# Expert weights gathered in halves, casts in two-row pieces, and first loads placed anew in an eight-core attention and expert kernel

## Chip, cores and metric

The kernel runs on all 8 cores of one Trainium2 chip. Each core computes one of eight batch elements with the same program; nothing passes between cores. The metric is the device time of the slowest core in microseconds.

## What is computed

The reference is one layer: layer normalisation with a modulation computed from `c`, gated linear attention, a second layer normalisation, and a mixture of experts in which each token goes to its two best of eight experts.

```python
h = _layernorm(x) * (1 + ca) + sa
x = x + ga * _L0_attn_ref(h, Wq, Wk, Wv, Wg, Wgk1, Wgk2, bgk2, Wout, rms_w)
h = _layernorm(x) * (1 + cb) + sb
# _L0_ffn_ref, N = 2048 tokens a core:
logits = xf @ router_w.T            # 8 experts
top_v, top_i = top_k(softmax(logits), 2)   # renormalised to gate
for e in range(8):
    hh = gelu(xf @ w1r[:, e, :])    # 1024 -> 2048
    out = out + gate[:, e:e + 1] * (hh @ w2r[e])   # 2048 -> 1024
x = x + gb * out
```

## The kernel before

Names of the engines: PE is TensorE, DVE is VectorE, ACT is ScalarE, POOL is GpSimd, SP is SyncE. R, SA, SB, O and T are PSUM banks.

**Attention stage.** The 2048 tokens are worked through in 16 blocks of 128. In iteration i POOL adds the residual of block i - 1, loads a piece of the modulation, issues cast pieces and scatters a finished block. A finished row (normalised, bf16, with token number and gates, 2064 B) goes to the DRAM table `xrows`, once for each of its two experts, at a position that DVE computes (`posi`). `scatter_rows(c)` (line 484) issues two indirect DMAs for block c.

**Casts.** Experts 1 to 6 are stored as f32. While the attention stage runs, `precast` copies all of their w1 and half of their w2 to bf16 tables in DRAM (`w1b`, `w2b`): 72 pieces of 128 rows of 2048 elements, so 512 KB of bf16 each, DRAM to DRAM. Three go out first, then six per iteration from i = 3 on; the last iteration, i = 14, has the three that remain. The other half of w2 is cast on its way into SBUF, from `w2m`.

**Expert stage.** 39 slots of 128 rows each. There are two queues of slots: queue 0 uses SBUF tiles `wqk` (w1) and `wv` (w2), queue 1 uses `wg` and `wo`; queue 0 begins with expert 0 and goes up, queue 1 begins with expert 7 and goes down. Slots 0, 1 and 2 are queue 0's, then they alternate. A weight matrix is 4 MB in bf16 and has four quarters (1 MB) with a semaphore each. PE's order per slot: the four first products of the next slot (line 1137, 8 matmuls each, one quarter of w1 each), with hidden and row transposes between them, then the second product of this slot (line 1160, 32 matmuls, a quarter of w2 per 8). `first_w1(q, js)` and `first_w2(q, js)` load the quarters of experts 0 and 7 directly (lines 445 and 451).

**Reload.** After each product of slot s POOL issues an indirect gather of the same quarter for the next slot of that queue (`next_w1`, `next_w2`; lines 530 and 537). Its index list holds row numbers beyond the bound when the expert stays the same, and then no row is read, but the DMA is issued and counts up its semaphore all the same. DVE computes the lists (`widx`, `widx2`) once, after the last block's positions. POOL's order in iteration s: row gather of slot s + 5, `next_w1(s + 1)`, `next_w2(s)`, then the accumulating scatter of slot s into y (line 598), which waits for the scatter before. All of these, and the casts and first loads, go through POOL's one DMA queue, q0; loads of x and stores of y go through SP's.

**Between the stages** POOL issues, in this order: `first_w1(0)` and two pieces of `first_w2(0)` in iteration 14, scatters 12, 13, 14, `first_w2(0,(2,))`, scatter 15; it waits for all scatters, then `gather_rows(0)`, waits for DVE's tables, `gather_rows(1)` to `(4)`, `first_w1(1,(0,))`, `next_w1(0)`, `first_w2(0,(3,))`, `first_w1(1,(1,))`, and then enters the loop over slots, in whose first three rounds the rest of expert 7 follows. `gather_rows(0)` needs only a small index of its own (`gidx0`).

DVE waits, before it writes `posi` of block c, for scatters of its parity:

```python
if c > 3:
    ve.wait_ge(d_sc[c % 2], 32 * (c // 2 - 1))
```

Of the kernel before, what the change touches and what calls it, by code (L numbers as in the profile page):

```python
# [52 lines left out]

MIDDLE = (1, 6, 2, 5, 3, 4)

SEQ = slot_order()
# [6 lines left out]
def build_program():  # L63
# [24 lines left out]
    rows_d = nc.dram_tensor("xrows", [NE * CAP, ROW // 2], I32).ap()  # L88
    w1g_d = w1b_d.rearrange("(r c) n -> r (c n)", c=2)
    w2g_d = w2b_d.rearrange("(r c) n -> r (c n)", c=2)  # L90
    w2f_d = w2m_d.rearrange("(r c) n -> r (c n)", c=2)

    with contextlib.ExitStack() as st:
# [112 lines left out]
        val, pad = tab("val", 40), tab("pad", 40)  # L206
        gidx, widx = tab("gidx", 40, I32), tab("widx", 160, I32)
        wof2, widx2 = tab("wof2", 40), tab("widx2", 80, I32)
        gate, geq, sidx = tab("gate", 4), tab("geq", 4), tab("sidx", 4, I32)
# [146 lines left out]
        with nc.Block() as block:  # L356
# [46 lines left out]
            def _(g):  # L403
# [38 lines left out]
                def first_w1(q, js=range(4)):  # L442
                    for j in js:
                        r0 = 7168 * q + j * 256
                        g.dma_start(out=w1q[q][:, j * 4096:(j + 1) * 4096].rearrange("p (c n) -> p c n", c=2),
                                    in_=w1_d[r0:r0 + 256, :].rearrange("(p c) n -> p c n", c=2)).then_inc(d_w1[q][j], 16)

                def first_w2(q, js=range(4)):
                    for j in js:
                        r0 = 1024 * q + j * 256  # L450
                        g.dma_start(out=w2q[q][:, j * 4096:(j + 1) * 4096].rearrange("p (c n) -> p c n", c=2),
                                    in_=w2_d[r0:r0 + 256, :].rearrange("(p c) n -> p c n", c=2)).then_inc(d_w2[q][j], 16)

                def precast(n0, n1):
                    for n in range(n0, min(n1, 72)):
                        e = MIDDLE[n // 12]
                        m = n % 12
                        if m < 8:
                            r0, r1 = e * 1024 + m * 128, (e - 1) * 1024 + m * 128
                            g.dma_start(out=w1b_d[r1:r1 + 128, :],  # L460
                                        in_=w1_d[r0:r0 + 128, :]).then_inc(d_pre[e], 16)
                        else:
                            r0, r1 = (e - 1) * 1024 + (m - 8) * 128, (e - 1) * 512 + (m - 8) * 128
                            g.dma_start(out=w2b_d[r1:r1 + 128, :],
                                        in_=w2m_d[r0:r0 + 128, :]).then_inc(d_pre[e], 16)

# [22 lines left out]
                for i in range(3, 15):  # L489
                    O, Rr = i - 1, i - 2  # L490
                    g.wait_ge(d_x[O % 4], 16 * xslot_loads(O))
                    residual(O, 0)
                    residual(O, 1)
                    if i < 11:
                        gb_piece(i - 3)
                    if i == 3:
                        scatter_rows(0)
                    elif i == 12:
                        g.wait_ge(t_rk, 9)
                        g.memset(gbz, 0.0).then_inc(p_z, 1)  # L500
# [12 lines left out]

                rows_end = g.to_reg(NE * CAP - 1)
                weights_end = g.to_reg(3071)
                halves_end = g.to_reg(1535)

# [9 lines left out]

                def gather_w1(s, j):
                    c = 4 * ORDER[s] + j
                    g.indirect_dma_start(  # L530
                        out=w1q[QUEUE[s]][:, j * 4096:(j + 1) * 4096], out_offset=None, in_=w1g_d,
                        in_offset=bass.IndirectOffsetOnAxis(widx[:, c:c + 1], 0),
                        bounds_check=weights_end, oob_is_err=False).then_inc(d_w1[QUEUE[s]][j], 16)

                def gather_w2(s, j):
                    c = 2 * ORDER[s] + j if j < 2 else 4 * ORDER[s] + j
                    g.indirect_dma_start(
                        out=w2q[QUEUE[s]][:, j * 4096:(j + 1) * 4096], out_offset=None,
                        in_=w2g_d if j < 2 else w2f_d,
                        in_offset=bass.IndirectOffsetOnAxis((widx2 if j < 2 else widx)[:, c:c + 1], 0),  # L540
                        bounds_check=halves_end if j < 2 else weights_end, oob_is_err=False).then_inc(d_w2[QUEUE[s]][j], 16)
# [64 lines left out]
            def _(pe):  # L606
# [540 lines left out]
                def second_product(s):  # L1147
# [292 lines left out]
            def _(ve):  # L1440
# [462 lines left out]
                def v3(a, m):  # L1903
                    return a.rearrange("p (a b) -> p a b", b=m)
# [46 lines left out]
                chained(ve.tensor_tensor(out=chg, in0=chg, in1=okb, op=ALU.mult))  # L1951
                ve.tensor_scalar(out=wof, in0=es, scalar1=512.0, scalar2=float(BIG - 512),
                                 op0=ALU.mult, op1=ALU.add)
# [3 lines left out]
                ve.tensor_tensor(out=v3(widx, 4), in0=b3(wof, 4), in1=b2(wbase, 40),  # L1957
                                 op=ALU.add).then_inc(v_tab, 1)

                chained(ve.tensor_scalar(out=wof2, in0=es, scalar1=256.0, scalar2=float(BIG - 256),  # L1960
                                         op0=ALU.mult, op1=ALU.add))
                chained(ve.scalar_tensor_tensor(out=wof2, in0=chg, scalar=-float(BIG), in1=wof2,
                                                op0=ALU.mult, op1=ALU.add))
                ve.tensor_tensor(out=v3(widx2, 2), in0=b3(wof2, 2), in1=b2(wbase[:, 0:2], 40),
                                 op=ALU.add).then_inc(v_tab, 1)

# [142 lines left out]
```

## Time and profile before

| | us |
|---|---|
| median of the three runs shown | 1499.12 |
| the three runs | 1499.12, 1572.77, 1414.78 |
| the profiled execution | 1414.78 |
| its slowest core's span (core 1) | 1413.2 |
| all cores' spans | 1356.0 to 1413.2 |
| PE busy on core 1 | 1252.7 (89%) |
| POOL busy on core 1 | 529.2 (37%) |
| bytes moved by core 1's DMA | 201.61 MB, 143 GB/s |

The page is of one execution on its slowest core. Times count from the first instruction. Matmul ends are modelled, so a busy PE need not be a fast one; its granted clock is listed by stretch. The DMA share is the mean busy share of the core's 16 DMA engines and can go a little over 1, because a packet is counted where it starts. "issue" is idle time that nothing in the profile explains. A row names its releaser by the semaphore event that came last, which need not be the one waited for.

### The profile page before, as it was taken

The numbers are of one execution on the slowest core, as the hardware profiler recorded it, in microseconds if no ns is written. First come the engines' busy times: TensorE is split into PE (matmuls) and PEld (weight loads), VectorE is DVE, ScalarE is ACT, GpSimd is POOL, SyncE is SP. The second block draws the span as 40 slices with busy tenths as digits, with TensorE's granted clock in tenths as the row PEclk, the third lists the DMA queues.
The fourth block names the chain that finished last, engine by engine and source line by source line (L and its number), as shares of the span: only waits on it lengthen the run. The fifth ranks groups of instructions, "written<-read, shape, count | busy, mean of one in ns | idle before, by whom it ended". The sixth has DMA issues, their size and how long they took to land.

```text
span 1413.2 us, 23525 instructions; the slowest of 8 cores (1356.0 to 1413.2 us)
## 1 busy us (share of the span) xinstructions
PE 1252.7 (89%) x7553; PEld 612.7 (43%) x7553; DVE 664.7 (47%) x1727; ACT 438.0 (31%) x876; POOL 529.2 (37%) x566
## 2 busy tenths in 40 slices
PE   1789897999999999999937999998999999989996
PEld 1334443444444444444413445443444444444443
DVE  1422665666677676666673333332333333232331
ACT  1244525555556555555411111111111111111110
POOL 3000002222111222221114666656666665666651
PEclk9999999999999999999967999999999999999998
DMA  9998898787898888696996967973887269723742
GB/s 169 181 174 139 145 160 130 115 128 125 123 135 129 118 133 130 111 160 105 145 177 126 168 112 220 237 153 46 243 224 159 46 163 275 165 39 54 223 77 45
DMA packets 70950, 201.61 MB, mean 143 GB/s; under 512 B 40844, under 2 KB 41228, under 8 KB 58416
## 3 DMA queue, kind: packets, MB, share of 16 engines
q0 software_dynamic: 64640, 180.27, 71.2%
q1 hardware_dynamic: 6192, 19.83, 4.5%
q8 instruction: 66, 1.08, 0.3%
q14 instruction: 52, 0.43, 0.1%
HBM read 576.74 MB, written 76.09 MB: 462 GB/s over the span
## 4 chain that ended last, share of the span: by engine, by line
PE 72%; DVE 8%; DMA 8%; issue 7%; ACT 3%; POOL 1%; DVEq 1%; another core or an unknown queue 0%; ACTq 0%; POOLq 0%
PE R L1137 19%; PE R L644 15%; PE SA L1160 9%; PE SB L1160 9%; PE R L710 7%; PE T L609 4%; PE O L609 2%; DMA mst<-wmod 2%; DVE U L1480 1%; DMA wo<-WoutT 1%; DVE sg L1490 1%; PE O L660 1%; DMA xrows<-row,posi 1%; DVE kd L1663 1%; DMA wqk<-w1b,widx 1%
## 5 line engine op out<-in xcount | busy, mean ns | idle before, releaser
L1436 ACT ACTIVATE he<-R 128x512 bf16<-128x512 f32 x156 | 91.1, 597 | 566.0 <-PE R L1137 320.1
L1137 PE MATMUL R<-wqk,hT 128*128 128x512 bf16 x672 | 165.8, 388 | 13.1 <-issue 7.5
L484 POOL DMA_INDIRECT xrows<-row,posi x28 | 28.9, 1032 | 357.8 <-DVE posi L1645 314.5
L1137 PE MATMUL R<-wg,hT 128*128 128x512 bf16 x576 | 141.4, 388 | 5.2 <-issue 5.2
L2014 DVE SCALAR_TENSOR_TENSOR yb<-SA,gate,gbc 128x512 f32<-128x512 f32 x39 | 29.3, 751 | 235.9 <-PE SB L1160 173.8
L1505 DVE TENSOR_SCALAR hT<-T,modc 128x128 bf16<-128x128 bf16 x416 | 109.5, 335 | 63.1 <-PE T L609 46.9
L1160 PE MATMUL SA<-wv,heT 128*128 128x512 bf16 x336 | 128.8, 383 | 3.6 <-issue 2.0
L1160 PE MATMUL SB<-wv,heT 128*128 128x512 bf16 x336 | 128.6, 383 | 0.9 <-issue 0.7
L2007 DVE COPY heT<-O 128x1024 bf16<-128x1024 bf16 x78 | 53.2, 689 | 151.8 <-remote 113.2
L1160 PE MATMUL SA<-wo,heT 128*128 128x512 bf16 x288 | 110.2, 383 | 2.2 <-DMA wo<-w2t 2.2
L1160 PE MATMUL SB<-wo,heT 128*128 128x512 bf16 x288 | 110.2, 383 | 0.0
L710 PE MATMUL R<-wo,ogT 128*128 128x512 bf16 x448 | 105.8, 385 | 1.2 <-DMA wo<-WoutT 1.2
L1137 PEld LDWEIGHTS R<-wqk,hT 128*128 128x128 bf16 x672 | 63.7, 99 | 87.0 <-issue 27.3
L530 POOL DMA_INDIRECT wqk<-w1b,widx x80 | 79.4, 993 | 50.0 <-issue 19.0
L644 PE MATMUL R<-wv,hT 128*128 128x512 bf16 x416 | 96.3, 379 | 0.2 <-DVE kd L1663 0.2
L644 PE MATMUL R<-wg,hT 128*128 128x512 bf16 x416 | 96.3, 379 | 0.0
L644 PE MATMUL R<-wqk,hT 128*128 128x512 bf16 x400 | 91.1, 380 | 0.0
L598 POOL DMA_INDIRECT y<-yb,sidx x39 | 63.1, 1617 | 63.1 <-DVE yb L2014 22.1
L1137 PEld LDWEIGHTS R<-wg,hT 128*128 128x128 bf16 x576 | 54.8, 99 | 65.0 <-issue 12.9
L530 POOL DMA_INDIRECT wg<-w1b,widx x68 | 67.4, 992 | 40.7 <-remote 15.7
L1269 ACT ACTIVATE Sb<-U,ebl 128x512 bf16<-128x512 f32 x120 | 77.2, 712 | 1.5 <-DVE U L1476 1.3
L710 PEld LDWEIGHTS R<-wo,ogT 128*128 128x128 bf16 x448 | 41.6, 99 | 52.2 <-issue 9.0
(370 smaller groups left out, 1987.1 us busy)
## 6 DMA issues: line engine op xcount, KB each, us to landing
w1b<-w1t POOLq DMA_DIRECT2D x48, 512.0 KB, 23.6
w2b<-w2m POOLq DMA_DIRECT2D x24, 512.0 KB, 18.7
xring<-x SPq DMA_DIRECT2D x19, 512.0 KB
y<-xring SPq DMA_DIRECT2D x16, 512.0 KB, 6.1
mst<-wmod POOLq DMA_DIRECT2D x8, 768.0 KB, 16.8
mst<-wmod POOLq DMA_DIRECT2D x8, 512.0 KB, 21.3
wqk<-WqkT POOLq DMA_DIRECT2D x4, 1024.0 KB, 46.0
wv<-WvT POOLq DMA_DIRECT2D x4, 1024.0 KB, 70.5
```

What stands on the lines that cost most here:

```text
L530: g.indirect_dma_start(out=w1q[QUEUE[s]][:, j * 4096:(j + 1) * 4096], out_offset=None, in_=w1g_d, in_offset=bass.IndirectOffsetOnAxis(widx ...
L598: g.indirect_dma_start(out=y_d, out_offset=bass.IndirectOffsetOnAxis(sidx[:, s % 4:s % 4 + 1], 0), in_=yb[s % 4], in_offset=None, compute_ ...
L609: mm = pe.transpose(dst[:, k * 128:(k + 1) * 128], src[:, (k0 + k) * 128:(k0 + k + 1) * 128], identb)
L644: mm = pe.matmul(bank, h[:, k * 128:(k + 1) * 128], w[:, w0:w0 + 512], start=(k == 0), stop=(k == 7))
L710: mm = pe.matmul(bank, og[k // 8][:, k % 8 * 128:(k % 8 + 1) * 128], wo[:, w0:w0 + 512], start=(k == 0), stop=(k == 15))
L1137: mm = pe.matmul(R[(4 * s + j) % 3], hT2[s % 2][:, k * 128:(k + 1) * 128], w1q[q][:, w0:w0 + 512], start=(k == 0), stop=(k == 7))
L1160: mm = pe.matmul(Y2[hf], heT[:, f * 128:(f + 1) * 128], w2q[q][:, w0:w0 + 512], start=(f == 0), stop=(f == 15))
L1269: act.activation(out=Sb[:, kb * 512:(kb + 1) * 512], in_=U[:, kb * 512:(kb + 1) * 512], func=AF.Copy, scale=ebl[:, G % 4 * 8 + kb:G % 4 * ...
L1436: act.activation(out=he[s % 2][:, j * 512:(j + 1) * 512], in_=R[(4 * s + j) % 3], func=AF.Gelu).then_inc(a_he, 1)
L1505: mm = ve.tensor_scalar(out=dst[:, k * 128:(k + 1) * 128], in0=src[:, k * 128:(k + 1) * 128], scalar1=col(c_scale, k), scalar2=col(c_bias, ...
L2007: ve.tensor_copy(out=heT[:, u * 1024:(u + 1) * 1024], in_=Th2[u]).then_inc(v_heT, 1)
L2014: ve.scalar_tensor_tensor(out=yb[s % 4][:, hf * 512:(hf + 1) * 512], in0=Y2[hf], scalar=gate[:, s % 4:s % 4 + 1], in1=gbc[:, hf * 512:(hf ...
```

## The change

Four things, some with a new layout of the weights made on the host:

- Gathers: a matrix is reloaded in two halves of 2 MB, each with a DRAM row of 16 KB per partition (w2's second half: 32 KB of f32), instead of four quarters. A half is issued when both of its quarters are used up, and PE waits for it whole. First loads stay in quarters. The index lists are half as long.
- Casts: a piece still has 128 rows, but its access pattern goes over pairs of rows, 16 groups of 4 pairs. Iterations get 6 or 7 pieces (`CAST_END`), and iteration 14 gets none.
- `first_w2(0,(2,))` stands ahead of scatter 14 instead of behind it; `first_w2(0,(3,))` directly behind `gather_rows(0)`; `first_w1(1,(0,))` between row gathers 2 and 3.
- The host arranges w1 and w2 so that two neighbouring quarters share a DRAM row.

```diff
+CAST_END = (3, 9, 15, 21, 28, 34, 41, 47, 54, 60, 66, 72, 72)
...
-    w1g_d = w1b_d.rearrange("(r c) n -> r (c n)", c=2)
+    w1g_d = w1b_d.rearrange("(r c) n -> r (c n)", c=4)
...
                 def first_w1(q, js=range(4)):
                     for j in js:
-                        r0 = 7168 * q + j * 256
+                        r0, c0 = 7168 * q + j // 2 * 512, j % 2 * 2
+                        rows4 = w1_d[r0:r0 + 512, :].rearrange("(p c) n -> p c n", c=4)
                         g.dma_start(out=w1q[q][:, j * 4096:(j + 1) * 4096].rearrange("p (c n) -> p c n", c=2),
-                                    in_=w1_d[r0:r0 + 256, :].rearrange("(p c) n -> p c n", c=2)).then_inc(d_w1[q][j], 16)
+                                    in_=rows4[:, c0:c0 + 2, :]).then_inc(d_w1[q][j], 16)
...
+                def row_pairs(w, r):
+                    return w[r:r + 128, :].rearrange("(a b c) n -> b a (c n)", b=16, c=2)
...
-                            g.dma_start(out=w1b_d[r1:r1 + 128, :],
-                                        in_=w1_d[r0:r0 + 128, :]).then_inc(d_pre[e], 16)
+                            g.dma_start(out=row_pairs(w1b_d, r1), in_=row_pairs(w1_d, r0)).then_inc(d_pre[e], 16)
...
-                    precast(3 + (i - 3) * 6, 9 + (i - 3) * 6)
+                    precast(CAST_END[i - 3], CAST_END[i - 2])
...
                 scatter_rows(13)
+                first_w2(0, (2,))
                 scatter_rows(14)
-                first_w2(0, (2,))
                 scatter_rows(15)
...
-                def gather_w1(s, j):
-                    c = 4 * ORDER[s] + j
+                def gather_w1(s, u):
+                    c = 2 * ORDER[s] + u
                     g.indirect_dma_start(
-                        out=w1q[QUEUE[s]][:, j * 4096:(j + 1) * 4096], out_offset=None, in_=w1g_d,
+                        out=w1q[QUEUE[s]][:, u * 8192:(u + 1) * 8192], out_offset=None, in_=w1g_d,
...
-                    for j in range(4):
-                        g.wait_ge(t_w1, 4 * s + j + 1)
-                        gather_w1(n, j)
+                    for u in range(2):
+                        g.wait_ge(t_w1, 4 * s + 2 * u + 2)
+                        gather_w1(n, u)
...
-                    for j in range(4):
-                        g.wait_ge(t_w2, 4 * s + j + 1)
-                        gather_w2(n, j)
+                    for u in range(2):
+                        g.wait_ge(t_w2, 4 * s + 2 * u + 2)
+                        gather_w2(n, u)
...
                 gather_rows(0)
+                first_w2(0, (3,))
                 g.wait_ge(v_tab, 1)
                 gather_rows(1)
                 gather_rows(2)
+                g.wait_ge(t_g, 64)
+                first_w1(1, (0,))
                 gather_rows(3)
                 gather_rows(4)
-                g.wait_ge(t_g, 64)
-                first_w1(1, (0,))
                 next_w1(0)
-                first_w2(0, (3,))
                 first_w1(1, (1,))
...
                     q = QUEUE[s]
-                    pe.wait_ge(d_w1[q][j], 16 * (TURN[s] + 1))
+                    if TURN[s] == 0 or j % 2 == 0:
+                        pe.wait_ge(d_w1[q][j], 16 * (TURN[s] + 1))
...
-                        if f % 4 == 0:
+                        if f % (4 if TURN[s] == 0 else 8) == 0:
                             pe.wait_ge(d_w2[q][f // 4], 16 * (TURN[s] + 1))
```

## Rows read from the trace of the kernel before

**Rows 1.** The list of cores: span and mean granted clock of TensorE.
```profile
core 0: 1383.3 us, clock 0.974
core 1: 1413.2 us, clock 0.965
...
core 4: 1356.0 us, clock 0.979
```

**Rows 2.** Busy us (PE, PEld, DVE, ACT, POOL), clock, DMA share, GB/s; cores 1, 4.
```profile
760.00:1413.00 653.00, 609.00 (x3405) 297.00 (x3403) 207.81 (x576) 89.91 (x154) 395.03 (x376) 0.97 0.65 146
...
760.00:1356.00 596.00, 578.08 (x3304) 290.93 (x3366) 206.09 (x563) 90.36 (x152) 390.55 (x370) 0.99 0.67 146
```

**Rows 3.** Groups of instructions: busy us, mean ns, then idle before and its releasers.
```profile
L1137 PE MATMUL R<-wqk,hT 128*128 128x512 bf16 x672 | 165.8, 388 | 13.1 <-issue 7.5 <-DVE hT L1505 3.3 <-DMA wqk<-w1b,widx 2.0
L1137 PE MATMUL R<-wg,hT 128*128 128x512 bf16 x576 | 141.4, 388 | 5.2 <-issue 5.2
L1160 PE MATMUL SA<-wv,heT 128*128 128x512 bf16 x336 | 128.8, 383 | 3.6 <-issue 2.0 <-DVE heT L2007 1.5
...
L1160 PE MATMUL SA<-wo,heT 128*128 128x512 bf16 x288 | 110.2, 383 | 2.2 <-DMA wo<-w2t 2.2
```

**Rows 4.** The chain of waits: start us, us, what; 733 to 831 us.
```profile
733.44 10.76 DMA xrows<-rowl,posi
...
745.46 3.35 DMA rg<-xrows,gidx
...
752.42 9.50 PE R L1137 x32
...
764.94 1.90 PE R L1137 x8
...
767.82 13.80 DMA wqk<-w1b,widx
...
815.08 13.17 DMA wo<-w2t
...
831.34 2.36 PE R L1137 x8
```

**Rows 5.** The same by stretch, core 1, columns as in rows 2.
```profile
300.00:400.00 100.00, 97.07 (x596) 46.54 (x594) 68.96 (x169) 53.94 (x114) 24.21 (x33) 1.00 0.81 125
...
670.00:675.00 5.00, 5.00 (x25) 2.29 (x24) 4.13 (x7) 3.60 (x8) 0.00 (x0) 1.00 0.91 105
...
700.00:715.00 15.00, 14.25 (x81) 6.80 (x80) 12.26 (x27) 2.19 (x9) 1.12 (x1) 1.00 1.03 165
...
860.00:865.00 5.00, 5.00 (x31) 2.52 (x30) 1.41 (x2) 0.60 (x1) 3.08 (x4) 1.00 1.00 401
```

**Rows 6.** Timeline of POOL: start us, us, instruction, idle before it; core 1.
```profile
625.94 2.54 POOL L460 DMA_DIRECT2D w1b<-w1t  x5
...
665.27 1.58 POOL L464 DMA_DIRECT2D w2b<-w2m  x3
675.42 2.36 POOL L445 DMA_DIRECT2D wqk<-w1t  x4 [8.57 <-PE R L644]
...
727.46 0.59 POOL L451 DMA_DIRECT2D wv<-w2t  x1
...
763.68 0.60 POOL L451 DMA_DIRECT2D wv<-w2t  x1
...
856.91 0.99 POOL L530 DMA_INDIRECT wqk<-w1b,widx  x1 [0.27 <-issue]
```

**Rows 7.** Timeline of DVE around the index tables, core 1.
```profile
731.26 0.17 DVE L1645 CAST posi<-sm 128x2 int32<-128x2 f32 x1 [0.17 <-DMA xrows<-row,posi]
...
750.06 2.11 DVE L1505 TENSOR_SCALAR hT<-T,modc 128x128 bf16<-128x128 bf16 x8 [6.75 <-PE T L609]
```

**Rows 8.** The chain of waits, two slots later on.
```profile
862.27 1.73 PE R L1137 x8
...
877.42 1.73 PE R L1137 x8
```

More of the change, by code:

```diff
@@ L88, in build_program @@
     rows_d = nc.dram_tensor("xrows", [NE * CAP, ROW // 2], I32).ap()
-    w1g_d = w1b_d.rearrange("(r c) n -> r (c n)", c=2)
-    w2g_d = w2b_d.rearrange("(r c) n -> r (c n)", c=2)
-    w2f_d = w2m_d.rearrange("(r c) n -> r (c n)", c=2)
+    w1g_d = w1b_d.rearrange("(r c) n -> r (c n)", c=4)
+    w2g_d = w2b_d.rearrange("(r c) n -> r (c n)", c=4)
+    w2f_d = w2m_d.rearrange("(r c) n -> r (c n)", c=4)
     with contextlib.ExitStack() as st:
@@ L206, in build_program @@
         val, pad = tab("val", 40), tab("pad", 40)
-        gidx, widx = tab("gidx", 40, I32), tab("widx", 160, I32)
-        wof2, widx2 = tab("wof2", 40), tab("widx2", 80, I32)
+        gidx, widx = tab("gidx", 40, I32), tab("widx", 80, I32)
+        wof2, widx2 = tab("wof2", 40), tab("widx2", 40, I32)
         gate, geq, sidx = tab("gate", 4), tab("geq", 4), tab("sidx", 4, I32)
@@ L459, in precast @@
                             r0, r1 = e * 1024 + m * 128, (e - 1) * 1024 + m * 128
-                            g.dma_start(out=w1b_d[r1:r1 + 128, :],
-                                        in_=w1_d[r0:r0 + 128, :]).then_inc(d_pre[e], 16)
+                            g.dma_start(out=row_pairs(w1b_d, r1), in_=row_pairs(w1_d, r0)).then_inc(d_pre[e], 16)
                         else:
                             r0, r1 = (e - 1) * 1024 + (m - 8) * 128, (e - 1) * 512 + (m - 8) * 128
-                            g.dma_start(out=w2b_d[r1:r1 + 128, :],
-                                        in_=w2m_d[r0:r0 + 128, :]).then_inc(d_pre[e], 16)
+                            g.dma_start(out=row_pairs(w2b_d, r1), in_=row_pairs(w2m_d, r0)).then_inc(d_pre[e], 16)
                 def residual(c, hf):
@@ L508, in _ @@
                 scatter_rows(13)
+                first_w2(0, (2,))
                 scatter_rows(14)
-                first_w2(0, (2,))
                 scatter_rows(15)
                 rows_end = g.to_reg(NE * CAP - 1)
-                weights_end = g.to_reg(3071)
-                halves_end = g.to_reg(1535)
+                weights_end = g.to_reg(1535)
+                halves_end = g.to_reg(767)
                 def gather_rows(s):
@@ L526, in gather_rows, with gather_w2 @@
                         bounds_check=rows_end, oob_is_err=False).then_inc(d_row[s % NRG], 16)
-                def gather_w1(s, j):
-                    c = 4 * ORDER[s] + j
+                def gather_w1(s, u):
+                    c = 2 * ORDER[s] + u
                     g.indirect_dma_start(
-                        out=w1q[QUEUE[s]][:, j * 4096:(j + 1) * 4096], out_offset=None, in_=w1g_d,
+                        out=w1q[QUEUE[s]][:, u * 8192:(u + 1) * 8192], out_offset=None, in_=w1g_d,
                         in_offset=bass.IndirectOffsetOnAxis(widx[:, c:c + 1], 0),
-                        bounds_check=weights_end, oob_is_err=False).then_inc(d_w1[QUEUE[s]][j], 16)
-                def gather_w2(s, j):
-                    c = 2 * ORDER[s] + j if j < 2 else 4 * ORDER[s] + j
+                        bounds_check=weights_end, oob_is_err=False).then_inc(d_w1[QUEUE[s]][2 * u], 16)
+                def gather_w2(s, u):
+                    c = ORDER[s] if u == 0 else 2 * ORDER[s] + 1
                     g.indirect_dma_start(
[L538 to L541, printed above, removed]
+                        out=w2q[QUEUE[s]][:, u * 8192:(u + 1) * 8192], out_offset=None,
+                        in_=w2g_d if u == 0 else w2f_d,
+                        in_offset=bass.IndirectOffsetOnAxis((widx2 if u == 0 else widx)[:, c:c + 1], 0),
+                        bounds_check=halves_end if u == 0 else weights_end,
+                        oob_is_err=False).then_inc(d_w2[QUEUE[s]][2 * u], 16)
                 def next_w1(s):
@@ L1951, in _ @@
                 chained(ve.tensor_tensor(out=chg, in0=chg, in1=okb, op=ALU.mult))
-                ve.tensor_scalar(out=wof, in0=es, scalar1=512.0, scalar2=float(BIG - 512),
+                ve.tensor_scalar(out=wof, in0=es, scalar1=256.0, scalar2=float(BIG - 256),
                                  op0=ALU.mult, op1=ALU.add)
@@ L1956, in _ @@
                                                 op0=ALU.mult, op1=ALU.add))
-                ve.tensor_tensor(out=v3(widx, 4), in0=b3(wof, 4), in1=b2(wbase, 40),
+                ve.tensor_tensor(out=v3(widx, 2), in0=b3(wof, 2), in1=b2(wbase[:, 0:2], 40),
                                  op=ALU.add).then_inc(v_tab, 1)
-                chained(ve.tensor_scalar(out=wof2, in0=es, scalar1=256.0, scalar2=float(BIG - 256),
+                chained(ve.tensor_scalar(out=wof2, in0=es, scalar1=128.0, scalar2=ptb,
                                          op0=ALU.mult, op1=ALU.add))
@@ L1963, in _ @@
                                                 op0=ALU.mult, op1=ALU.add))
-                ve.tensor_tensor(out=v3(widx2, 2), in0=b3(wof2, 2), in1=b2(wbase[:, 0:2], 40),
-                                 op=ALU.add).then_inc(v_tab, 1)
+                ve.tensor_single_scalar(out=widx2, in_=wof2, scalar=float(BIG - 128),
+                                        op=ALU.add).then_inc(v_tab, 1)
                 def slot_columns(s):
@@ L2052 @@
     routerT = cc(router_w.T.reshape(8, 128, 8).transpose(1, 0, 2).reshape(128, 64))
-    w1t = cc(w1.reshape(8, 128, 8, 4, 512).transpose(2, 3, 1, 0, 4).reshape(8192, 2048))
-    w2r = w2.reshape(8, 4, 4, 128, 1024).transpose(0, 1, 3, 2, 4).reshape(8192, 2048)
+    w1t = cc(w1.reshape(8, 128, 8, 2, 2, 512).transpose(2, 3, 1, 4, 0, 5).reshape(8192, 2048))
+    w2r = w2.reshape(8, 2, 2, 4, 128, 1024).transpose(0, 1, 4, 2, 3, 5).reshape(8192, 2048)
     w2t = cc(np.concatenate([w2r[0:1024], w2r[7168:8192]], axis=0))
```

5 lines of the change are left out of this document (3 added, 2 removed).

## Prediction

> **What bounds the kernel now.** I read the list of cores first, because the time is that of the slowest. The eight cores run the same program in 1356.0 (core 4) to 1413.2 us (core 1) [rows 1]. The slowest is core 1, so the sum is made on it. The profiled execution took 1414.78 us, 1.6 us more than core 1's span. It is also the shortest of the three runs shown. Their median, 1499.12 us, lies 84 us higher. That spread belongs to one unchanged program and is no term of the sum, which is made against 1414.78; a time measured on executions like the longer two would lie above mine by as much.
>
> Then the busy times by stretch. From 760 us on, core 1's PE is busy 609 of 653 us; core 4 does the same slots in 596 us with 578 busy [rows 2]. So the expert slots (half the time) are bound by PE, and core 1 loses up to 57 us there against core 4. Which line waits for which weights is in the groups of instructions: over all 39 slots, first products waited 2.0 us for `wqk<-w1b,widx`, second products 2.2 us for `wo<-w2t`, and the other two groups waited for no DMA [rows 3]. A gather that nobody waits for is not worth making cheaper. What the change can win lies where PE stands still, between the two stages.
>
> That place is read from the chain of waits [rows 4]. The last scatter is issued at 733.44 and lands 10.76 us later. The first row gather (745.46) takes 3.35, and the first product begins at 752.42. PE idles nearly all of this time. A row gather of the same 0.26 MB takes 3.35 us with its latency, so some 7 us of the 10.76 is queueing. The DMA rings explain it: between 700 and 715 us their share is 1.03 at 165 GB/s [rows 5]. At that rate 1 MB (one quarter of an expert matrix, in bf16) takes 6.35 us. A cast piece of 512 KB goes at 105 GB/s (the stretch 670 to 675), so 5.0 us.
>
> **Part 1: no casts in the last iteration.** Three pieces issued at 665.27 are gone [rows 6], 3 x 5.0 = 15 us of DMA. They start about 2 us after issue and end near 682. `first_w1(0)` is issued at 675.42 (it waits for PE) and could start near 677.5. So the queue behind it is 4.5 us shorter, not 15: the other 10 us ran in a gap that stays empty. From there on the rings are full, and first loads, scatters, the third `first_w2` piece and scatter 15 all move by 4.5 us. Scatter 15 still goes out at 733.44. The chain names DMA for the step before, and the timeline shows DVE's `posi` cast released by a scatter [rows 7], but line 1645 for block 15 asks only for 192 counts, the scatters up to block 11. The 0.17 us idle is the ordinary distance of chained DVE instructions, so nothing is won there. Bounds: below, 0 if the rings have slack that I do not see. Above, 6.75 us: DVE stood idle that long before it moved the first tile of columns [rows 7], and its index tables end there. I take **-4.5 us**.
>
> **Part 2: the third piece ahead of scatter 14.** It was issued at 727.46, between scatters 14 and 15 [rows 6]. It lay ahead of scatter 15 before and lies there after, so with a full queue the landing of 15 does not move. Scatter 14 lands later, but is waited for together with 15. **0**.
>
> **Part 3: the fourth piece right behind `gather_rows(0)`.** It came at 763.68, now some 22 us earlier; row gathers 1 and 2 queue behind it, then `first_w1(1,(0,))`, then row gathers 3 and 4, then the semaphores of slot 1's weight gathers. These skip every row, since the expert is the same, but their counts pass through the same rings. Counted from the issue of `gather_rows(0)`: 3.35 + 6.35 + 2 x 1.3 + 6.35 + 2 x 1.3 = 21.3 us. PE wants slot 1's first product 764.94 - 745.46 = 19.5 us after that issue [rows 4]. A new wait of about 2 us. Behind PE then stand hidden transposes and slot 0's second product, and ACT and DVE wait for them. Bounds: 0 if the loads overlap better, 3 if 1 MB takes 6.9 us (the two loads in the 13.80 us row). **+2.0 us**, and half of the clock's price below, **+1.0**.
>
> What this piece leaves is a shorter queue. At 767.82 slot 2's gather took 13.80 us because two pieces (763.68 and the next) were ahead of it; with one ahead it lands in time. **-2.0 us**, the whole wait [rows 3, 4]. Every later piece of expert 7 also finds the queue 6.35 us shorter, and is paced by PE's progress instead. The last one is issued at 815.08 and took 13.17 us, 2.2 us too late. With nothing in front of it 1 MB needs about 8.4. So **-2.2 us**. Behind this stall PE ran slowly: from 828.25 (815.08 + 13.17) to 831.34 it did 8 matmuls that take 1.73 us at full clock [rows 8], and the next eight took 2.36 [rows 4]. That is 1.4 + 0.6, less some 0.2 of latency: 1.8 us at the lower of the clock's two levels (1.2 GHz for 2.4). **-1.8 us**. If the piece gains nothing these two are 0.
>
> **Part 4: gathers in halves.** Per slot POOL issues 4 gathers fewer, about 5 us of its time at 0.99 + 0.27 each [rows 6], off the path: PE sets the pace. The cost would be a late reload, because a half is issued only when its second quarter is free and must land whole before its first. Take the change of expert: the last quarter of w1 goes out at 856.91 [rows 6], data move at 401 GB/s in 860 to 865 [rows 5], so 4 MB take some 13 us, and the slot that needs them begins at 877.42; one slot is 15.15 us [rows 8]. The new first half has 10 us to spare where a quarter costs 2.2. For w2 the second half is released when its second product ends (32 matmuls, 6.9 us) and needed in the middle of the second product two slots on, so 2 x 15.15 - 6.9 + 3.5 = 26.9 us later; its 2 MB cast from f32 need 12.7 us. **0**; with the cover gone, each half costs 2.2 us per change. PE's dropped waits and the smaller tables: 0, DVE waits for rows anyway.
>
> The Trainium skill (DMA: Bandwidth & Descriptors, Anatomy of one DMA) gives each DMA of this kind about 2.0 us of fixed cost beside its bytes. By it 28 real gathers fewer would free an estimated 56 us of transfer. The row at 401 GB/s [rows 5] shows quarters already overlapping, and nobody waits for them, so the sum would be the same by row, and 56 us lower only if they ran one by one on the path.
>
> **Part 5: casts of two rows, 6 or 7 per iteration.** An iteration lasts 39.3 us (625.94 to 665.27) [rows 6], and DMA's share in this stage is 0.81 [rows 5], so 7.5 us are free. A seventh piece takes 5.0. The price of a two-row piece is unknown: 3.2 us if it runs at the 165 GB/s of the loads, 5.0 if as before. Either is hidden. **0**.
>
> Sum: -4.5 + 2.0 + 1.0 - 2.0 - 2.2 - 1.8 = -7.5, so 1414.8 - 7.5 = **1407.3 us**. With the bounds: -6.75 + 0 - 6.0 gives 1402, and 0 + 3 + 1.8 gives 1420.
>
> **Rivals.**
> - *The change moves nothing* (1415): the queue's 4.5 us are eaten by the later row gathers, and the stalls at slots 2 and 3 only shift. For it: one added megabyte at the very start. Against it: the two stalls have their cause in the queue. 0.15.
> - *The die's stalls shrink* (1386). Core 1 loses 57 us against core 4 on the same program [rows 2]; much is put to "issue". Should half as many descriptors and skipped rows halve that, 28 us go. Against it: core 4 has the same descriptors and hardly any loss. 0.12.
> - *The casts spill over* (slower, 1442). If a two-row piece costs over 6.2 us (7.5 us free over 6.2 pieces), each iteration hands work on. At 7 us, 66 pieces x 2 us less 11 x 7.5 free is 50 us, of which some 15 fit into the gap before 675: scatter 15 is late by 35, less the 7.5 won. It decides from about 6.8 us on. Against it: no row comes near such a price. 0.06.
> - *Reloads come late* (1430): a half that lands behind its need stalls PE 2.2 us and drops the clock for 1.8, at some six changes of expert. Against it: the 10 us of slack. 0.05. The Trainium skill (DMA: Bandwidth & Descriptors, Queues, rings and completion order) says that a DMA engine drains a whole packet before it turns to another queue; by that, larger rows could also hold up other traffic. No row here shows such a hold-up.
>
> **How the numbers follow.** The sum's own case has 0.62. The range holds it and most of the others, and the spread among cores with one program, 30 us between cores 0 and 1 of one die [rows 1]: 1384 to 1440. Over 2% faster (under 1386.5) takes half of the second rival and a lucky slowest core: 0.10. Over 2% slower (above 1443) takes the two last rivals and an unlucky core: 0.09. Within 2%, about what a measurement of this kernel can tell from no change: 0.81.
>
> **What would show it.** Part 1: the last scatter's landing drops from 10.76 to 6 or 7 us, and the first product starts near 748. Part 3: a new DMA wait before slot 1's first product, none at slot 2, none for `wo<-w2t`. Part 4: 4 weight gathers per slot, still no DMA wait in the four groups of first and second products. Part 5: no casts after 665 and share near 0.9 before. I am wrong if the first product does not move, if a wait for `wqk` or `wo` appears at the changes of expert, or if PE's "issue" time changes by tens of microseconds.

## The result and the profile after

The changed kernel takes 1365.9 us (median of 12 executions, 1363.3 the fastest) where the kernel before, run beside it, takes 1419.4 (14 executions): a ratio of 0.9689, interval 0.9663 to 0.9714. That is 3.1% faster and outside the range on record. Now and then an execution of either kernel is disturbed, one die at a lower clock and some per cent longer; the ratios and the means over cores here leave those out, while a median is that of all executions.

The profiled execution took 1363.83 us. Its list of cores, for those of [rows 1] and the slowest:

```profile
core 0: 1357.7 us, clock 0.973
core 1: 1356.3 us, clock 0.976
...
core 4: 1357.6 us, clock 0.975
core 5: 1362.2 us, clock 0.974
```

Core 4, the fastest before, gained nothing (1356.0 to 1357.6). Core 1, the slowest, lost 57 us, and core 0 lost 26. Most of the gain is the disappearance of a difference between the dies: the mean span of cores 0 to 3 falls from 1398.6 to 1358.0 us, that of cores 4 to 7 from 1366.5 to 1360.1. From slowest to slowest the span falls by 51.0 us (1413.2 to 1362.2). The first product moves from 752.42 to 741.18, 11.2 us, and what follows it shrinks from 660.8 to 621.0, 39.8 us. So most of it is won in the expert slots, where the sum had put little.

Busy time from the first product to the end, columns as in [rows 2]; core 1, before and after:

```profile
752.42:1413.20 660.78, 616.58 (x3428) 299.90 (x3428) 210.78 (x592) 91.11 (x156) 396.81 (x377) 0.97 0.65 147
```

```profile
738.98:1356.30 617.32, 597.61 (x3428) 297.25 (x3428) 212.97 (x592) 93.14 (x156) 250.36 (x229) 0.99 0.67 157
```

Both rows hold the same 3428 matmuls. PE stood idle for 44.2 us before and for 19.7 after, and it was busy for 616.6 and 597.6. So of the 57 us that core 1 lost, 13.4 are the earlier first product, 24.5 are less standing still, and 19.0 are matmuls that took less time. The granted clock, 0.97 of 661 us and 0.99 of 617, puts some 14 of these 19 down to the clock; that is an estimate, as the rows have two digits. POOL's busy time went from 397 to 250 us, with 229 instructions for 377.

Who PE waited for between 800 and 1300 us, on core 1 (us in total, times, longest). Before:

```profile
PE R L1137 <- issue: 10.4, 17, 1.4
PE T L609 <- issue: 9.6, 15, 1.4
PE SA L1160 <- DMA wo<-w2t: 2.2, 1, 2.2
```

After:

```profile
PE SA L1166 <- DMA wo<-w2m,widx: 3.2, 1, 3.2
PE SA L1166 <- DMA wo<-w2t: 1.7, 1, 1.7
PE SA L1166 <- DMA wv<-w2m,widx: 1.2, 1, 1.2
PE R L1143 <- DMA wqk<-w1b,widx: 0.6, 1, 0.6
```

The 32 "issue" waits of these two lines are gone. Waits for DMAs of half a matrix, 5.0 us in all, are new on this core. What such an "issue" wait looked like is in the timeline of PE of the kernel before, core 1:

```profile
914.11 0.38 PE L1137 MATMUL R<-wqk,hT 128*128 128x512 bf16 x1 [0.26 <-issue]
914.86 0.38 PE L1137 MATMUL R<-wqk,hT 128*128 128x512 bf16 x1 [0.37 <-issue]
915.57 0.38 PE L1137 MATMUL R<-wqk,hT 128*128 128x512 bf16 x1 [0.33 <-issue]
...
918.49 0.37 PE L609 MATMUL T<-consb,rg 128*128 128x128 bf16 x2 [0.47 <-issue]
```

These matmuls belong to a group of eight whose only wait stands ahead of the first. They start 0.71 or 0.75 us apart, or twice that; a full row of eight takes 1.73 [rows 8], 0.22 each. I call such a cluster a stop. Behind it PE runs slowly, as the stretches of the same core show (the last three numbers are clock, DMA share and GB/s):

```profile
915.00:920.00 5.00, 2.38 (x12) 1.06 (x11) 0.57 (x1) 1.16 (x3) 2.00 (x2) 0.78 1.00 276
920.00:925.00 5.00, 5.00 (x14) 1.78 (x13) 3.25 (x13) 1.12 (x3) 2.85 (x3) 0.54 0.08 15
```

PE had been idle for more than half of 915 to 920. In the next 5 us it was granted 0.54, close to the lower of its levels (1.2 GHz for 2.4). A stop is paid for twice, by the pause and by the lower clock behind it.

The groups of instructions that answer to [rows 3], on core 5:

```profile
L1143 PE MATMUL R<-wqk,hT 128*128 128x512 bf16 x672 | 161.1, 384 | 5.0 <-DMA wqk<-w1b,widx 2.5 <-DVE hT L1511 2.5
L1143 PE MATMUL R<-wg,hT 128*128 128x512 bf16 x576 | 136.1, 379 | 0.0
...
L1166 PE MATMUL SA<-wv,heT 128*128 128x512 bf16 x336 | 127.3, 379 | 1.8 <-DVE heT L2013 1.5 <-DMA wv<-w2m,widx 0.2
...
L1166 PE MATMUL SA<-wo,heT 128*128 128x512 bf16 x288 | 110.4, 383 | 7.5 <-DMA wo<-w2m,widx 5.3 <-DMA wo<-w2t 2.2
```

No group has "issue" any more. The chain of waits of the same core, beside [rows 4]:

```profile
727.70 5.23 DMA xrows<-rowl,posi
...
741.18 4.99 PE R L1143 x16
...
746.92 7.17 DMA wqk<-w1b,widx
...
754.33 3.50 PE R L1143 x8
...
803.33 13.75 DMA wo<-w2t
...
819.11 1.73 PE R L1143 x8
```

The last scatter lands after 5.23 us instead of the 10.76 of core 1 before. There is a new wait at slot 1 (746.92), none at slot 2, and the one for `wo<-w2t` at slot 3 is still there.

### The profile page after: what moved, and what is told of

Read it like the earlier page. It is cut to its first block, busy times and chain, and to the rows that moved or that the text cites. A ratio compares the mean times of both kernels' runs of the same rounds, so it can differ in the third digit from the quotient of the medians.

```text
span 1362.2 us, 23081 instructions; the slowest of 8 cores (1356.0 to 1362.2 us)
## 1 busy us (share of the span) xinstructions
PE 1233.9 (91%) x7553; PEld 610.2 (45%) x7553; DVE 667.1 (49%) x1727; ACT 440.5 (32%) x876; POOL 384.0 (28%) x418
## 3 DMA queue, kind: packets, MB, share of 16 engines
q8 instruction: 66, 1.08, 0.3%
## 4 chain that ended last, share of the span: by engine, by line
PE 74%; DVE 9%; DMA 8%; issue 5%; ACT 3%; DVEq 1%; POOL 1%; ACTq 0%; another core or an unknown queue 0%; POOLq 0%
PE R L1143 18%; PE R L649 16%; PE SA L1166 9%; PE SB L1166 9%; PE R L715 7%; PE T L614 4%; PE O L614 2%; DMA wo<-w2m,widx 2%; DMA mst<-wmod 2%; DVE U L1486 1%; DVE sg L1496 1%; DMA xrows<-row,posi 1%; PE O L665 1%; DVE kd L1669 1%; DMA wo<-w2t 1%
## 5 line engine op out<-in xcount | busy, mean ns | idle before, releaser
L1143 PE MATMUL R<-wqk,hT 128*128 128x512 bf16 x672 | 161.1, 384 | 5.0 <-DMA wqk<-w1b,widx 2.5
L1143 PE MATMUL R<-wg,hT 128*128 128x512 bf16 x576 | 136.1, 379 | 0.0
L1143 PEld LDWEIGHTS R<-wqk,hT 128*128 128x128 bf16 x672 | 63.7, 99 | 73.1 <-issue 10.0
L649 PE MATMUL R<-wg,hT 128*128 128x512 bf16 x416 | 96.3, 379 | 0.0
L649 PE MATMUL R<-wqk,hT 128*128 128x512 bf16 x400 | 91.5, 382 | 0.0
L1486 DVE SCALAR_TENSOR_TENSOR U<-U,ebl,SA 128x512 f32<-128x512 f32 x56 | 41.8, 747 | 38.6 <-PE SB L675 36.1
L649 PEld LDWEIGHTS R<-wqk,hT 128*128 128x128 bf16 x400 | 38.5, 98 | 49.2 <-issue 5.9
```

The lines of the kernel that those rows point to most:

```text
L649: mm = pe.matmul(bank, h[:, k * 128:(k + 1) * 128], w[:, w0:w0 + 512], start=(k == 0), stop=(k == 7))
L1486: ve.scalar_tensor_tensor(out=blk, in0=blk, scalar=ebl[:, e0:e0 + 1], in1=banks[j], op0=ALU.mult, op1=ALU.add).then_inc(v_U, 1)
```

## Experiments

**Theory.** Something that the weight gathers bring with them makes PE stop on one die; halving their number all but ends it. **Rivals.** (a) The casts' new shape, schedule and places won the time. (b) PE's own waits at each quarter caused the stops. If the gathers are the cause, it may be (c) the 128 skipped rows of each, (d) any DMA on POOL, or (e) POOL's busy time alone. In the kernel before, the long die was cores 0 to 3 on some chips and 4 to 7 on others; on the chips of the runs with eight direct DMAs, memsets, old cast shape, old places and the repetition it was 0 to 3, on those of all others 4 to 7. For each run the core shown is one of the die that was long on its chip.

**Only the halves.** The kernel before, with halves, their layout and PE's halved waits; the casts' shape and schedule and all places are the old ones. Part of its difference to the changed kernel (the moves of the first loads are left out):

```diff
-g.dma_start(out=row_pairs(w1b_d, r1), in_=row_pairs(w1_d, r0)).then_inc(d_pre[e], 16)
+g.dma_start(out=w1b_d[r1:r1 + 128, :],
+            in_=w1_d[r0:r0 + 128, :]).then_inc(d_pre[e], 16)
...
-precast(CAST_END[i - 3], CAST_END[i - 2])
+precast(3 + (i - 3) * 6, 9 + (i - 3) * 6)
```

> The kernel before with the gathers in halves and their layout and waits, but the casts, their schedule and the first loads as before. Theory A (PE's short stops in the expert slots of cores 0 to 3 come from the number of weight gathers POOL issues there, rows skipped or not): the stops go, cores 0 to 3 come down to within 10 us of cores 4 to 7, ratio to before 0.970 to 0.978, since only the 4 to 6 us of the earlier start are missing. Theory B (the stops come from how the casts or first loads are placed): cores 0 to 3 stay at 1385 to 1415 us, ratio 0.99 to 1.00.

**Only casts and places.** The kernel before, gathers in quarters, with the two-row pieces, `CAST_END` and the new places of the first loads.

> The kernel before with casts in two-row pieces on the new schedule and the three first loads placed anew, gathers in quarters as before. Theory A: the start of the slots moves by 4 to 9 us, the stops of cores 0 to 3 stay, ratio 0.990 to 0.997. Theory B: the stops go and the ratio is that of the whole change, 0.97.

Measured: halves alone 1375.0 us, ratio 0.9711 (0.9689 to 0.9733); casts and places alone 1408.6 us, ratio 0.9935 (0.9912 to 0.9959). The same stretch, core 5, of the first and then of the second:

```profile
800.00:1300.00 500.00, 487.97 (x2809) 242.91 (x2808) 171.79 (x473) 75.58 (x127) 212.12 (x193) 0.99 0.66 155
```

```profile
800.00:1300.00 500.00, 468.55 (x2606) 227.04 (x2605) 159.41 (x447) 68.56 (x118) 314.02 (x298) 0.97 0.67 151
```

And what PE waited for there in the second:

```profile
PE T L611 <- issue: 7.7, 13, 1.2
PE R L1139 <- issue: 7.6, 13, 1.2
PE SA L1162 <- issue: 6.2, 6, 1.9
```

The halves bring nearly the whole gain and end the stops: 3.6 us of "issue" remain in this stretch, against 24.2 with quarters. Casts and places bring 0.65% and leave the stops. Rival (a) holds only for that small part.

**PE's waits back.** The changed kernel, in which PE again waits at every quarter (on its half's semaphore).

```diff
-if TURN[s] == 0 or j % 2 == 0:
-    pe.wait_ge(d_w1[q][j], 16 * (TURN[s] + 1))
+u = j if TURN[s] == 0 else j - j % 2
+pe.wait_ge(d_w1[q][u], 16 * (TURN[s] + 1))
```

> The changed kernel with PE's waits for every quarter put back, on the half's semaphore, so they are met at once; PE has as many instructions as before. Theory C: the stops of cores 0 to 3 come back, ratio 0.98 to 1.00. Theory A: nothing changes, ratio 0.967 to 0.972.

Measured: 1369.4 us, ratio 0.9661 (0.9634 to 0.9689). On core 5 PE has 4.4 us of "issue" between 800 and 1300, about as with halves alone. Rival (b) falls.

**Four skipped gathers more.** The changed kernel with four more indirect gathers per slot. All of their rows lie beyond the bound, so nothing is read and the output stays. With them POOL issues as many indirect DMAs per slot as before the change.

```diff
+g.indirect_dma_start(
+    out=nil[:, k * 512:(k + 1) * 512], out_offset=None, in_=nil_src,
+    in_offset=bass.IndirectOffsetOnAxis(nidx, 0),
+    bounds_check=nil_end, oob_is_err=False).then_inc(d_nil[s % 2], 16)
```

> The changed kernel with four more indirect gathers per slot whose indices all lie out of bounds, so that POOL again issues as many as before and as many skipped rows pass the rings; nobody on PE waits for them. Its PE instructions and real gathers are those of the changed kernel. Theory A: the stops come back on cores 0 to 3, by half or more: ratio to before 0.98 to 1.00. Theory C (PE's own instruction stream, which has some 150 waits fewer, or the larger rows make the difference): no stops, ratio 0.967 to 0.972.

Measured: 1416.7 us, without an interval, beside 1415.9 for the kernel before; its cores 4 to 7 took 1394, 1415, 1386 and 1414 us, its cores 0 to 3 at most 1365. The time is back to that of the kernel before, with all else of the change in place. The 1416.7 us are those of a single execution. In the profile, which is of another one (1442.0 us), all four cores of this die have "issue" waits between 800 and 1300 and the other four have none.

**The same with 16 rows.** `nil[0:16, ...]` and `nidx[0:16, :]`: an eighth of the skipped rows.

> The changed kernel with four more indirect gathers per slot, all out of bounds, as before, but of 16 rows each instead of 128: POOL issues as many DMAs as with 128 rows, while an eighth of the skipped rows pass the rings. Theory A1 (it is the issuing itself that stops PE): the stops come back as with 128 rows, the slower die's cores at 1385 to 1440 us, time 1400 or more. Theory A2 (it is the skipped rows, one tiny packet and one descriptor each): time within 10 us of the changed kernel, 1365 to 1375.

Measured: 1420.1 and 1431.2 us, without an interval, beside 1418.1. The stretch on core 5:

```profile
800.00:1300.00 500.00, 463.21 (x2563) 222.71 (x2562) 156.57 (x435) 68.30 (x116) 301.46 (x294) 0.97 0.64 151
```

And what PE waited for in it:

```profile
PE R L1166 <- issue: 9.7, 18, 1.3
PE T L637 <- issue: 9.0, 12, 1.7
PE SB L1189 <- issue: 5.8, 9, 1.1
PE SA L1189 <- issue: 5.5, 11, 1.2
```

As many stops with an eighth of the rows: rival (c) falls. What counts here is the number of indirect DMAs and not the rows that they skip.

**Four direct DMAs more.** In the place of each skipped gather a plain DMA of 128 pieces of 64 bytes, issued by POOL:

```diff
+g.dma_start(out=nil[:, k * 512:k * 512 + 32], in_=consb_d[:, 0:32]).then_inc(d_nil[s % 2], 16)
```

> The changed kernel with four more direct DMAs per slot of 128 rows of 64 bytes each, issued by POOL in the places of the extra gathers. Theory A1: POOL's issue of them costs PE about as much, if a little less since a direct DMA keeps POOL 0.6 us and not 1.0: 1390 or more. Theory A2 in the form that any 128 small packets do it: 1390 or more too. If only skipped rows of an indirect gather do it: 1365 to 1375.

Measured: 1373.6 us, ratio 0.969 (0.9648 to 0.9731). Core 5:

```profile
800.00:1300.00 500.00, 488.33 (x2801) 242.97 (x2802) 171.87 (x472) 75.34 (x127) 293.29 (x321) 0.99 0.70 157
```

No stop, with more DMAs in the stretch than with quarters (321 POOL instructions against 298) and PE busy as in the run with halves only. Rival (d) falls for this number. One issue took 667 ns here against 903 for a gather of 16 rows, so POOL's time was a little lower, which the next two runs were to settle.

**Eight direct DMAs more.** Two in place of each.

> The changed kernel with eight direct DMAs of 128 rows of 64 bytes per slot instead of four. POOL's time for them is then 8 x 0.6 = 4.8 us, about that of four extra indirect gathers. If stops follow POOL's time in the issue of any DMA, or the number of descriptors: 1400 or more. If only indirect DMAs cause them: 1370 to 1380.

Measured: 1382.2 us, ratio 0.9763 (0.974 to 0.9785). On this chip core 1 is the one to look at; its stretch:

```profile
800.00:1300.00 500.00, 485.74 (x2796) 241.99 (x2795) 172.54 (x478) 75.94 (x128) 361.60 (x450) 0.99 0.75 169
```

And PE's waits in it:

```profile
PE SA L1188 <- DMA wv<-w2m,widx: 6.0, 1, 6.0
PE SA L1188 <- DMA wv<-w2b,widx: 5.5, 1, 5.5
PE SA L1188 <- DMA wo<-w2m,widx: 2.1, 1, 2.1
PE R L1165 <- issue: 0.6, 1, 0.6
```

POOL is busier than it ever was with quarters (361.6 us against 319.1), and still PE does not stop. It costs some 10 us by another way: the reloads of w2 come late, 13.6 us of waits, as POOL gets to them later.

**Filled with memsets.** Four memsets of 128 x 1024 f32 per slot on POOL (979 ns each) in the place of the extra gathers; no DMA.

```diff
+g.memset(nil[:, 0:2048].bitcast(F32), 0.0).then_inc(p_z, 1)
```

> The changed kernel with four POOL memsets of 128x1024 f32 per slot in the places of the four extra gathers, some 1 us each and each waiting for the one before, so that POOL is about as busy as with the gathers but issues no more DMAs. If PE's stops follow how busy POOL is: time 1400 or more. If they follow the issue of indirect DMAs: 1365 to 1380.

Measured: 1374.7 us, ratio 0.975 (0.9709 to 0.979). Core 1, long on this chip in the kernel before:

```profile
800.00:1300.00 500.00, 493.64 (x2866) 247.10 (x2865) 176.65 (x486) 78.22 (x131) 337.60 (x323) 1.00 0.70 170
```

POOL busier than with quarters, and no stop. Rival (e) falls.

**Two skipped gathers more.**

> The changed kernel with two more skipped gathers of 128 rows per slot, half the dose. If the loss grows in proportion: half of what four cost, 1390 to 1400 us. If it has a threshold near the number that the kernel before issued: 1365 to 1375.

Measured: 1375.7 and 1375.9 us, without an interval. In the profiled one core 5 has 7.2 us of "issue" between 800 and 1300 and 488.0 busy. So two more cost little and four cost 40 us or more: the loss isn't in proportion to the number. Most of it comes between 8 and 10 indirect DMAs in a slot of 15.15 us (changed: 4 weight gathers, the row gather and y's scatter are 6; before: 10). It is not gone below that: 7.2 us of "issue" at eight on core 5, and up to 4.4 at six (the run with PE's waits back). Only two executions stand behind the time with eight and three behind those with ten skipped ones, so no sharper edge than this is shown.

**Casts in their old shape; old places; the same again.** The changed kernel with pieces of 128 whole rows; with the three first loads where they stood before; and unchanged, beside the memsets.

> The changed kernel with the cast pieces in their old shape (128 whole rows), on the new schedule and with the new places of the first loads. My steps put nothing on the shape of the casts: within 3 us of the changed kernel, 1363 to 1370. If the two-row pieces are themselves what moves the attention stage's end: 1370 to 1376, as far as the kernel with only the halves is.

> The changed kernel with the three first loads of experts 0 and 7 where they stood before, casts as changed. My steps give the places -2.0 (slot 2's wait) -4.0 (slot 3's wait and its clock) +3.0 (slot 1's new wait and clock), so undoing them should cost 3 us: 1367 to 1371. If the places bring nothing: 1364 to 1367, and the start of the slots is as in the changed kernel either way.

> The changed kernel itself, as the yardstick for the variants run on this chip: ratio 0.966 to 0.970, 1363 to 1370 us, no stops.

Measured: 1374.4 us, ratio 0.9736 (0.9693 to 0.978); 1372.0, ratio 0.9692 (0.9671 to 0.9713); and 1372.6, ratio 0.9715 (0.9692 to 0.9738). The changed kernel itself came out at 0.9689 and at 0.9715 on two occasions, so a third of a per cent between two variants says nothing. That each of these parts is worth less than about 0.5% is what can be said of the time.

The traces say more of the places. POOL waits for all scatters before `gather_rows(0)`, so the time from the issue of the last scatter to that of this gather shows how long the landing took. Its mean over the eight cores is 11.6 us before the change (9.9 to 13.8), 12.4 with halves only, 10.1 with the old places (7.5 to 14.1), 6.4 in the changed kernel (5.8 to 7.1) and 6.0 with casts and places alone. POOL on core 3, with the old places and then in the changed kernel:

```profile
722.03 0.60 POOL L454 DMA_DIRECT2D wv<-w2t  x1
...
728.00 0.97 POOL L488 DMA_INDIRECT xrows<-rowl,posi  x1 [0.27 <-issue]
737.93 1.05 POOL L527 DMA_INDIRECT rg<-xrows,gidx  x1 [8.95 <-DVE widx L1970]
```

```profile
712.97 0.59 POOL L454 DMA_DIRECT2D wv<-w2t  x1
...
729.76 0.97 POOL L488 DMA_INDIRECT xrows<-rowl,posi  x1 [0.27 <-DMA xrows<-rowl,posi]
736.13 1.04 POOL L527 DMA_INDIRECT rg<-xrows,gidx  x1 [5.40 <-issue]
```

With the casts gone from iteration 14 but the third piece in its old place, the queue runs dry on four of the eight cores and fills again just ahead of the last scatter; the same core 3 in two stretches:

```profile
717.50:720.00 2.50, 0.69 (x7) 0.42 (x4) 2.01 (x13) 0.00 (x0) 0.18 (x1) 0.50 0.03 13
727.50:730.00 2.50, 0.00 (x0) 0.00 (x0) 1.92 (x9) 0.00 (x0) 1.20 (x2) 0.50 0.98 170
```

The earlier place puts the piece into this gap, 17 us ahead of the last scatter instead of 6. So the place brings 3.7 us of the shorter landing, and the casts by themselves 1.5, which lies within the spread of the cores. The place without the casts' new schedule was not run.

**A gather ahead of a first load.** To take away slot 1's new wait: the first half's gather for slot 1 goes out ahead of `first_w1(1, (0,))`.

```diff
-g.wait_ge(t_g, 64)
-first_w1(1, (0,))
...
-next_w1(0)
+g.wait_ge(t_w1, 2)
+gather_w1(1, 0)
+g.wait_ge(t_g, 64)
+first_w1(1, (0,))
+g.wait_ge(t_w1, 4)
+gather_w1(1, 1)
```

> The changed kernel with the first half of slot 1's (skipped) w1 gather ahead of the first quarter of expert 7's w1 and not behind it. The rings stay full, only the order changes. I expect the new DMA wait before slot 1's first product (2.5 us, and a drop of the clock behind it, on the slowest core) to go, and a time 1 to 4 us below the changed kernel's: 1361 to 1366. If the clock's drop has another cause, or another core is then the slowest, no difference that can be seen.

Measured: 1369.5 us, ratio 0.9654 (0.9592 to 0.9717), not to be told from the changed kernel. The wait before slot 1's first product is gone on all cores. Four of them wait 1.0 to 1.6 us at its third product instead, for the second half. No version that I ran beats the changed kernel.

## Why the prediction was wrong

The prediction said 1407.3 us, no change that can be measured, range 1384 to 1440. The median is 1365.9.

**The step that failed is part 4**, gathers in halves, costed at 0. It argued that the gathers and POOL's time are "off the path: PE sets the pace", and ahead of it stood "A gather that nobody waits for is not worth making cheaper". The waits for data were read rightly on core 1. What failed was the inference from them. PE lost time to these gathers without any wait on a semaphore, and 0.9711 with halves alone shows the size. The hint stood in rows that I had: 14.7 us of "issue" in three groups of matmuls [rows 3], and 609 us of PE busy where core 4 had 578 [rows 2]. These two stretches do not hold quite the same work, as core 4 began its slots 7.1 us earlier. From the first product on, core 1 took 660.8 us and core 4 took 610.7, so the slots account for 50 of the 57 us. I noted the 57 us as a loss between cores and treated it as a property of the die, not as something that the kernel causes. A timeline of one such wait would have shown PE pausing inside a group of eight matmuls. The last of my own signs of being wrong, a change of PE's "issue" time by tens of microseconds, is the one that came.

**The rival "the die's stalls shrink"** named the right place and half of the size: -28 us, chance 0.12. It took the loss to follow the number of descriptors and skipped rows. The 16-row run showed that rows don't matter, and the runs with two and four extra gathers showed that the loss is far from proportional: small at eight indirect DMAs per slot, full at ten. What I held against it ("core 4 has the same descriptors and hardly any loss") was no argument: the stops need the gathers and the die.

**Part 1** (predicted -4.5, bounds 0 and -6.75) has the right number for the wrong reason. The mean time from the last scatter's issue to `gather_rows(0)` fell by 5.2 us, but by only 1.5 with the old places. That the last scatter itself goes out at 727.70 on core 5, where core 1 had 733.44, is no gain: its issue lies between 724 and 735 us on the cores of either kernel, and core 5 had it at 726.7 before. Over the eight cores the mean start of the first product went from 749.9 to 743.6 us; on core 1, for which I had written near 748, it is at 739.0.

**Part 2** (0) is where most of that was won, 3.7 us. It said that "with a full queue the landing of 15 does not move". The queue wasn't full there once the casts were gone. So the 4.5 us of part 1 came out near the measured figure by luck.

**Part 3** was right in most of its terms on core 5. Slot 1 got its new wait, 2.50 us, with the next eight matmuls in 3.50 instead of 1.73 us: 2.5 + 1.8 where 2.0 + 1.0 stood. Two other cores had it too (1.4 and 3.0 us); on the remaining five, core 1 among them, there was none, which was the lower bound. Slot 2's wait (2.0 us) went, as predicted. Slot 3's wait for `wo<-w2t` did not: 1.7 us on core 1, 2.2 on core 5, where -2.2 was booked. "With nothing in front of it" was the error. In the stretches of core 1 the queue is as full as before, when its share was 1.06 and 1.08:

```profile
797.00:802.00 5.00, 5.00 (x36) 2.75 (x35) 2.46 (x4) 1.19 (x2) 3.48 (x4) 1.00 1.01 163
802.00:807.00 5.00, 5.00 (x30) 2.49 (x29) 2.96 (x12) 1.20 (x2) 2.46 (x3) 1.00 1.13 166
```

The timeline of POOL on core 1 has the first and the last of the four pieces of expert 7's w2:

```profile
776.89 0.61 POOL L454 DMA_DIRECT2D wo<-w2t  x1
...
798.96 0.60 POOL L454 DMA_DIRECT2D wo<-w2t  x1
```

They are released by PE's progress, 7.4 us apart on average, while one takes 6.35 at this rate, and the pieces of w1 stand ahead of them. A piece saved at the front was no piece saved at the end. The clock's 1.8 us did come, though the stall that they were tied to stayed: on core 5 the group of eight matmuls that starts at 819.11 takes 1.73 us instead of 2.36. That is luck as well.

**Part 4's other half**, that halves cause no late reload, was a little off. Core 5 waits 5.3 us once for `wo<-w2m,widx`, core 1 waits 5.0 in three waits. But the kernel before had such waits on cores that the prediction did not read: 2.2 us for the same tile on core 5, and on core 7 8.1 us in all for loads from `w2m`, where it has 8.3 after the change. The rival "reloads come late" priced 2.2 us and the clock at six changes of expert; on core 5 it came at one place. The "some 13 us" for 4 MB was also too long: at 401 GB/s they are 10.5.

**Part 5** (0) held. No cast is issued past 625 us on core 5, and the stretch 300 to 400 on core 1 has a DMA share of 0.84, less than the 0.9 that I named:

```profile
300.00:400.00 100.00, 96.16 (x593) 46.47 (x593) 71.73 (x173) 54.68 (x117) 21.73 (x31) 1.00 0.84 135
```

The sum of all that I had costed can be checked where there are no stops. On the chip of the runs with halves only and with casts and places only, cores 0 to 3 have none, and their mean span was 1363.8 us with the kernel before, 1357.0 with casts and places alone and 1361.5 with halves alone. So casts and places bring 6.8 us there, near the -7.5 of the sum. Nearly all of it is the earlier start: in the profiled execution of that run the first product starts at 743.3 us on average, 6.6 us earlier than before the change. So the slots, where part 3 had booked -3.0 net, gave little or nothing. What the prediction missed beyond that, it missed in the stops.

**The fixed cost of a DMA.** The run with four direct DMAs more added 156 DMAs at no cost that can be seen (0.969). The Trainium skill (DMA: Bandwidth & Descriptors, Anatomy of one DMA) gives each about 2.0 us of fixed cost. By that, and one by one, they would be an estimated 312 us. They lie beside each other and beside PE's work, as [rows 5] had shown for the quarters. That the estimate of 56 us in the prediction lies near the 51 us won is chance: four direct DMAs per slot in the place of the four gathers saved bring none of it back.

## What to carry to other kernels

Before calling an engine's idle time "issue" and passing on, take the timeline of one such wait, and then change how much the engines beside it issue; looking at what they do in the same microsecond would not have been enough here. A loss that only some cores have can still be caused by the kernel. Count the indirect DMAs that GpSimd issues per unit of work and not only their bytes: here the step from ten to six in 15 us was worth 2.9%, while four plain DMAs or memsets in their place cost nothing that could be told. When a load is moved forward in a queue, ask what paces the last piece, since a queue that stays full gives nothing back at its end. And when work is taken out of a queue, ask whether the next DMA is issued early enough to use the gap.

## What the runs showed of the hardware

- Indirect DMAs issued by POOL make PE pause on one die, without any semaphore between them, in clusters of pauses 0.7 to 0.9 us apart or about twice that. Ten indirect DMAs per 15.15 us gave 9 to 30 us of "issue" in 500 us on each core of that die, eight gave 1 to 7, six gave 0 to 4. Skipping 16 rows or 128 made no difference that can be told. With direct DMAs (four or eight per slot) or memsets of 1 us there were none, or up to 0.6 us.
- Only one die of a chip shows it, cores 0 to 3 on some chips and 4 to 7 on others. With two gathers more cores 0 to 3 have no "issue" of PE at all between 800 and 1300, beside core 5's 7.2 us; in the kernel before the one die took 1383 to 1413 us and the other 1356 to 1375 (profiled execution).
- What stays open: what an indirect DMA takes from PE, and why on one die only. The pauses don't coincide with the issues. In the kernel before, between 800 and 1300 us, POOL of core 1 is inside an indirect DMA's issue for 64% of the time, and 49% of PE's 23.2 us of pauses fall there; on cores 0, 2 and 3 it is 57, 66 and 46% of the pauses for 64 to 66% of the time. No run separates the supply of PE's instructions from other causes. The instruction queue q8 moved the same 66 packets, 1.08 MB, in both kernels, so the amount fetched there is not what changed. The extra gathers all skip their rows; extra ones that move data were not tried.
